# Cross attention of the second layer: VectorE's other work in smaller pieces, the values by quarters, a rough unit between two score chunks

## The chip, the cores and the metric

The kernel runs on one core of a Trainium2 chip. The metric is the device time of one execution in microseconds. Before the change the median of three runs is 3231.69 us (3223.66 to 3248.86).

## The reference

The program is a decoder of two layers on x (4 batches x 512 tokens x 256) with a context of 4 x 1024 x 256, all in float32: in each layer an attention, a cross attention and a mixture of experts, each followed by a layer norm of the sum. The change touches only the cross attention of the second layer:

```
xn = _layernorm(x, ln_gamma, ln_beta)
q = (xn @ w_q).reshape(B, SQ, 16, 64)
k, v = jnp.split(context @ w_kv, 2, axis=-1)     # each B, 1024 keys, 16 heads, 64
scores = jnp.einsum('bqhd,bkhd->bhqk', q * SCALE, k)
attn = jax.nn.softmax(scores, axis=-1)
out = jnp.einsum('bhqk,bkhd->bqhd', attn, v).reshape(B, SQ, INNER) @ w_out + b_out
x = _layernorm(x + out * jnp.tanh(gate[0]))
```

## The kernel before, in words

The stage works through 32 **pairs** of heads, 8 for each of the 4 batches; pair (b, p) is pair p of batch b, and q = 8b + p counts them. For every pair there are:

- **Projections** (`project_q`, `project_k`): queries (64 columns of each of two heads, bank 7) and keys (two halves, banks 4 and 5). Products keep float32's accuracy by splitting each factor in a high part (ScalarE copies it) and a residual (VectorE subtracts it): `high_w`/`low_w` for weights, `high_x`/`low_x`, `high_ctx`/`low_ctx`, `high_q`/`low_q`, `high_k`/`low_k`. They are made two pairs ahead.
- **Rough units** (`rough`, L2933), eight per pair, one pair ahead: rough scores of 128 queries with 512 keys for both heads, in banks 4 and 5. VectorE takes their maximum (`half_maxima`, L2747) and after each odd unit joins two of them (`maxima`, L2753, c_nm). The next rough unit waits until VectorE has read the banks. TensorE transposes the maxima (`turn_maxima`, bank 7, ScalarE copies them to c_MT).
- **Score chunks** (`scores`, L2959), eight per pair, each 128 keys x 512 queries x 2 heads, in banks 0 and 1 or 2 and 3. ScalarE takes the exponential (`exps`, L2649, c_E, a ring of six). POOL adds the chunks (`add`, L2560 and L2563, c_es) for the denominators.
- **Weighted values** (`weighted`, L2972), two chunks at a time in bank 6, copied by ScalarE (`keep_av`).
- **Denominators** (bank 7, `keep_den`), their `reciprocals` (four of 128 columns) and `normalise` (L2768, c_oT) on VectorE, two pairs later.

Once per batch there are the values (`values`, L2919, `keep_v`), the output projection (`project_out`, L2994, four chunks of 128 tokens, `add_out` on VectorE), the two layer norms (`stats`, `rstd`, `apply`: L99, L103, L109, L111, L117) and the transposes of x (`turn_x`).

**The order.** Every engine runs its own list, written out by hand, and semaphores join them; nothing overtakes on an engine. A pair has four steps s = 0 to 3. TensorE's step is: rough unit `before`, chunks 2s and 2s + 1, rough unit `after`, weighted values of the step before, in step 1 the denominators, rough unit `last` (step 3), and then the step's extra work: a values unit, a transpose of x, an output chunk. Step 3 ends with the projections. The rough units of the steps are

```
ROUGH = ((None, 0, None), (1, 2, None), (3, 4, None), (5, 6, 7))
```

VectorE's step is: the half maxima of the step's rough units, reciprocals, `normalise(q - 2)` (step 0), `low_w(q + 2)` (step 1), output sums, residuals of x and context (pair 6), the norms (step 1 of pairs 2 to 5) and in step 3 the residuals of queries and keys. Values units have 128 keys x 512 columns: half 1 in pairs 0 to 3 (banks 7 and 4), half 0 of the next batch in pair 7 (banks 4, 5 and 7), and half 0 of batch 0 in the prologue. The four output chunks of the batch before stand in pair 1 (banks 4, 4, 7, 5). SyncE's queue loads weights (after `low_w`) and context (after `low_ctx`); no other engine's queue carries a load in the loop.

Of the kernel before, what the change touches and what calls it, by code (L numbers as in the profile page):

```python
# [76 lines left out]
class Norm:  # L77
# [16 lines left out]
    def stats(self, g, dve, b, of=None):  # L94

        for t in range(TC):
            if of is None:
                dve.wait_ge(self.sum_ready, b * TC + t + 1)
            dve.bn_stats(self.st[:, t, :], self.t[:, t, :] if of is None else of(t)).then_inc(self.stats_ready, 1)  # L99
# [13 lines left out]
    def apply(self, dve, out, b, of=None):  # L113

        dve.wait_ge(self.rs_ready, b + 1)
        for t in range(TC):
            dve.tensor_scalar(out(t), self.t[:, t, :] if of is None else of(t), self.mv[:, t, 0:1], self.rs[:, t:t + 1],  # L117
                              ALU.subtract, ALU.mult).then_inc(self.x_ready, 1)
# [2312 lines left out]
def l1_cross_attention(nc, g, ctx_t, ln_gamma, ln_beta, w_q_d, w_kv_d, w_out_d, b_out, gate):  # L2431
# [8 lines left out]
    with ExitStack() as c:  # L2440
# [67 lines left out]
        def out_chunks(b, p, s):  # L2508

            if p == 1 and b >= 1 and s < 3:  # L2510
                return (((0, 4),), ((1, 4), (2, 7)), ((3, 5),))[s]
            return ()
# [35 lines left out]
        def _(pool):  # L2548
# [15 lines left out]

            def residual(b):
# [8 lines left out]
            for q in range(LAST):  # L2574
                b, p = divmod(q, NP)
                for k in range(1, NS):
                    add(q, k)
                    if k == 5 and p == 2 and b >= 1:
                        ln.rstd(g, pool, b - 1)
                    if k == 5 and p == 4 and b + 1 < B:  # L2580
                        pre.rstd(g, pool, b + 1)
                if p == 0 and b >= 1:
                    residual(b - 1)
            residual(B - 1)
# [3 lines left out]
        def _(act):  # L2588
# [37 lines left out]
            def keep_v(b, half, n, at):  # L2626
                m = NS * (2 * b + half) + n
                act.wait_ge(v_ready, m + 1)
                if b >= 1:
                    act.wait_ge(av_ready, 4 * (NP * (b - 1) + 4 * half + 4))  # L2630
                act.activation(V[:, n, half * 512:half * 512 + 512], bank[:, at, :], ACT.Copy).then_inc(V_ready, 1)
# [41 lines left out]
            for n in range(NS):  # L2673
                if n == 0:
                    act.wait_ge(wv_low, 1)
                keep_v(0, 0, n, n % 4)
# [6 lines left out]
            for q in range(GP):  # L2683
                b, p = divmod(q, NP)
                more, later = q + 1 < GP, q + 2 < GP
                for s in range(4):
                    exps(q, 2 * s)
                    exps(q, 2 * s + 1)
                    if s == 0 and q >= 1:
                        keep_av(q - 1)  # L2690
                    if s == 1:
                        if q >= 1:
                            keep_den(q - 1)
                        if later:
                            high_w(q + 2)
                    for unit in v_units(b, p, s):
                        keep_v(*unit)
                    if s == 2 and more:
                        keep_maxima(q + 1, 0)
                    if p == NP - 2 and b + 1 < B and s < 2:  # L2700
                        high_x(b + 1, s)
                        high_ctx(KC * (b + 1) + s)
# [12 lines left out]
        def _(dve):  # L2715
# [46 lines left out]
            def normalise(q):  # L2762
                b, p = divmod(q, NP)
                dve.wait_ge(rec_ready, 4 * q + 4)
                dve.wait_ge(avs_ready, q + 1)
                if p == 0 and b >= 1:
                    dve.wait_ge(out_ready, TC * b)
# [19 lines left out]
            def add_out(b, t, at):  # L2787
# [8 lines left out]
            def normed_x(b):  # L2796
                if b >= 2:
                    dve.wait_ge(ln.x_ready, TC * (b - 1))
                pre.apply(dve, lambda t: xn[:, t, :], b, lambda t: X[:, b * TC + t, :])
# [4 lines left out]
            normed_x(0)  # L2804
# [17 lines left out]
            for q in range(GP):  # L2822
                b, p = divmod(q, NP)
                more, later = q + 1 < GP, q + 2 < GP
                for s in range(4):
                    if more:
                        for u in ROUGH[s]:
                            if u is not None:
                                half_maxima(q + 1, u)
                                if u % 2:  # L2830
                                    maxima(q + 1, u // 2)
                    if s == 0 and q >= 2:
                        reciprocals(q - 2, 2)
                        reciprocals(q - 2, 3)
                        normalise(q - 2)
# [11 lines left out]
                    if s == 1 and later:  # L2847
                        low_w(q + 2)
# [288 lines left out]
```

## Time and profile before

| | |
|---|---|
| median of three runs | 3231.69 us |
| the profiled execution's own time | 3228.81 us |
| its span | 3227.1 us |
| TensorE's matmuls busy | 2734.4 us, 85% |
| VectorE, ScalarE, POOL busy | 53%, 44%, 38% |
| mean granted TensorE clock | 0.922 |
| pairs of this stage | from 1753.8 to about 2800 us |

How to read the rows below: a row of **stretches** has the stretch in us from the span's start, its length, then for PE (TensorE's matmuls), PEld (its weight loads), DVE (VectorE), ACT (ScalarE) and POOL the busy time and the count, then the granted clock (1.00 is the full one), the share of the DMA engines and GB/s. A row of **instructions in order of time** has start and duration in us, engine, line, operation, output and inputs, how many are joined, and in brackets the idle time before it and who ended that. A row of **waits** has who waited for whom, the sum in us, how often and the longest. A row of **groups** ends with busy us, mean ns of one and the idle time before.

### The profile page before, as it was taken

Reading aid. Unit: us, or ns where it says so; the run is one execution under the profiler, and the core shown is the slowest. Engines: PE = TensorE matmul, PEld = TensorE weight load, DVE = VectorE, ACT = ScalarE, POOL = GpSimd, SP = SyncE. Lnnn points to the kernel's source line nnn. Section 1 sums busy time; section 2 is a strip of 40 time slices with the busy share of each in tenths; the row PEclk is TensorE's granted clock in tenths of the full one; section 3 lists DMA queues with packets and bytes.
Section 4 is the critical chain, followed back from the end, with each engine's and each line's share of the span. In section 5 each row is a group of like instructions: output and inputs, shape, how many; then the busy total and the mean of one; then the engine's idle time right before and its main releaser. Section 6 shows DMA issues by size and latency. Waiting matters only on the chain. (4 is left out here: it accounts for less than half of the span.)

```text
span 3227.1 us, 46377 instructions
## 1 busy us (share of the span) xinstructions
PE 2734.4 (85%) x17424; PEld 1843.0 (57%) x17424; DVE 1724.1 (53%) x3038; ACT 1405.9 (44%) x2587; POOL 1234.7 (38%) x796
## 2 busy tenths in 40 slices
PE   7999999797599937888876988988988998768994
PEld 5665665565599933555544545544544554447993
DVE  3444444433455555666765676566567657632334
ACT  5867676320144414555543444334334433213441
POOL 3656565210256520111122555454545545202331
PEclk9999999897699977899988999999999999977997
DMA  2000000200377836433301000000000000005663
GB/s 79 1 1 1 1 1 1 77 1 27 121 236 233 229 99 130 84 73 67 66 5 61 11 7 24 8 7 22 9 7 17 8 7 7 27 7 169 217 216 128
DMA packets 156717, 200.90 MB, mean 62 GB/s; under 512 B 29265, under 2 KB 123729, under 8 KB 156497
## 3 DMA queue, kind: packets, MB, share of 16 engines
q1 hardware_dynamic: 146496, 175.61, 19.7%
q0 software_dynamic: 8064, 22.03, 2.2%
q8 instruction: 141, 2.31, 0.3%
q10 hardware_dynamic: 1936, 0.30, 0.1%
q14 instruction: 80, 0.65, 0.1%
HBM read 166.96 MB, written 27.79 MB: 60 GB/s over the span
## 5 line engine op out<-in xcount | busy, mean ns | idle before, releaser
L2563 POOL TENSOR_TENSOR c_es<-c_es,c_E 128x1024 f32<-128x1024 f32 x186 | 442.9, 2381 | 315.4 <-ACT c_E L2649 301.7
L2747 DVE TENSOR_REDUCE c_half_max<-bank 128x2 f32<-128x1024 f32 x256 | 312.1, 1219 | 178.2 <-PE bank L2933 177.1
L2649 ACT ACTIVATE c_E<-bank 128x1024 f32<-128x1024 f32 x256 | 248.9, 1023 | 132.0 <-PE bank L2959 132.0
L1627 PE MATMUL bank<-e_w2s,e_hT 128*128 128x256 f32 x1344 | 303.5, 379 | 0.0
L1590 ACT ACTIVATE e_hT<-bank,e_b1s 128x256 f32<-128x256 f32 x336 | 159.4, 475 | 296.3 <-PE bank L1616 296.2
L2972 PE MATMUL bank<-c_E,c_V 128*64 128x512 f32 x1024 | 270.4, 652 | 0.0
L1627 PEld LDWEIGHTS bank<-e_w2s,e_hT 128*128 128x128 f32 x1344 | 249.0, 190 | 30.5
L1694 DVE TENSOR_TENSOR e_w1l<-e_w1s,e_w1h 128x2048 fp32r<-128x2048 f32 x42 | 96.3, 2293 | 271.3 <-ACT e_w1h L1582 271.3
L2959 PE MATMUL bank<-c_q_split,c_k_split 64*128 64x512 f32 x1536 | 220.5, 391 | 0.0
L1965 POOL TENSOR_TENSOR t_A<-t_keys_r,t_wT 128x512 f32<-128x512 f32 x64 | 65.4, 1054 | 394.0 <-ACT t_wT L2041 394.0
L2933 PE MATMUL bank<-c_k_split,c_q_split 64*128 64x512 f32 x512 | 122.8, 472 | 104.2 <-DVE c_half_max L2747 92.4
L1616 PE MATMUL bank<-e_xTh,e_w1l 128*128 128x256 f32 x672 | 197.8, 294 | 10.4 <-DVE e_xTl L1689 10.1
L241 POOL TENSOR_TENSOR a_es<-a_es,a_E 128x1024 f32<-128x1024 f32 x64 | 151.9, 2373 | 132.5 <-ACT a_E L321 127.7
L318 ACT ACTIVATE a_E<-bank,a_rn 128x512 f32<-128x512 f32 x256 | 161.1, 682 | 86.8 <-PE bank L588 86.8
L1616 PE MATMUL bank<-e_xTh,e_w1h 128*128 128x256 f32 x672 | 190.1, 283 | 0.0
L1616 PE MATMUL bank<-e_xTl,e_w1h 128*128 128x256 f32 x672 | 190.1, 283 | 0.0
L2017 ACT ACTIVATE t_E<-bank,t_nmax 128x128 f32<-128x128 f32 (+3 forms) x256 | 132.9, 527 | 87.8 <-DVE t_nmax L2134 86.5
L2959 PEld LDWEIGHTS bank<-c_q_split,c_k_split 64*128 64x128 f32 x1536 | 147.8, 185 | 29.9
L2933 PEld LDWEIGHTS bank<-c_k_split,c_q_split 64*128 64x128 f32 x512 | 50.8, 187 | 193.2 <-DVE c_half_max L2747 152.4
L1649 POOL DMA_INDIRECT y_rows<-e_o,m_target x84 | 84.8, 1009 | 198.7 <-DVE e_o L1712 167.1
L2560 POOL TENSOR_TENSOR c_es<-c_E 128x1024 f32<-128x1024 f32 x31 | 73.8, 2380 | 207.5 <-ACT c_E L2649 207.5
L2972 PEld LDWEIGHTS bank<-c_E,c_V 128*64 128x64 f32 x1024 | 66.1, 144 | 125.5 <-issue 99.9
(362 smaller groups left out, 5917.5 us busy)
## 6 DMA issues: line engine op xcount, KB each, us to landing
e_w1s<-in_dram SPq DMA_DIRECT2D x42, 1024.0 KB
e_w2s<-in_dram SPq DMA_DIRECT2D x42, 1024.0 KB, 7.1
e_row<-in_dram SPq DMA_DIRECT2D x88, 128.0 KB, 6.5
e_fetched<-y_rows SPq DMA_DIRECT2D x16, 512.0 KB, 8.1
t_QS<-t_parts SPq DMA_DIRECT2D x64, 128.0 KB, 4.9
t_KS<-t_parts SPq DMA_DIRECT2D x64, 128.0 KB, 6.9
c_w_raw<-in_dram SPq DMA_DIRECT2D x64, 128.0 KB, 2.3
c_ctx<-in_dram SPq DMA_DIRECT2D x4, 1024.0 KB, 12.3
```

The costliest lines, as they stand in the source:

```text
L241: pool.tensor_tensor(into, into, chunk, ALU.add).then_inc(es_ready, 1)
L318: act.activation(E[:, m % ER, h, :], bank[:, 2 * (k % 2) + h, :], ACT.Tanh, scale=rn[:, q % 3, k, 1, h:h + 1]).then_inc(tanh_ready, 1)
L1590: act.activation(hT[:, f, :], h_bank(f), ACT.Gelu, bias=b1s[:, u, f:f + 1]).then_inc(hT_ready, 1)
L1616: i = pe.matmul(h_bank(f), w[:, u, kc, f * P:f * P + P], x[:, u, kc, :], start=(kc == 0 and n == 0), stop=(kc == KC - 1 and n == 2))
L1627: i = pe.matmul(bank[:, 4 + 2 * u + t, 0:D], hT[:, f, t * P:t * P + P], w2s[:, u, f, :], start=(f == 0), stop=(f == FC - 1))
L2017: act.activation(E[:, n % 2, h, 0:keys], bank[:, u % 3, 0:keys], ACT.Exp, bias=nmax[:, n % 2, h:h + 1], accum_out=sums[:, n % 2, h:h + 1]) ...
L2563: pool.tensor_tensor(into, into, chunk, ALU.add).then_inc(es_ready, 1)
L2649: act.activation(E[:, m % ER, :, :], src, ACT.Exp).then_inc(e_ready, 1)
L2747: dve.tensor_reduce(half_max[:, u % 4, :], bank[:, 4:6, :], AX.X, ALU.max, negate=True).then_inc(half_ready, 1)
L2933: m = pe.matmul(bank[:, 4 + h, :], QS[rows, q % 2, HI, t * P:t * P + P], KS[rows, q % 2, HI, half * 512:half * 512 + 512], start=True, sto ...
L2959: m = pe.matmul(bank[:, 2 * (k % 2) + h, :], lhs, rhs, start=(n == 0), stop=(n == 3))
L2972: m = pe.matmul(bank[DH * h:DH * h + DH, 6, :], V[:, k, p * P + DH * h:p * P + DH * h + DH], E[:, (NS * q + k) % ER, h, :], start=(k == 0) ...
```

## The change

- **Values by quarters.** A unit has 256 columns (a quarter) and two chunks of 128 keys, 12 products of 256 columns; there are four units for each quarter. Quarter 1 stands in pairs 0 and 1, quarter 2 in 2 and 3, quarter 3 in 4 and 5, and quarter 0 of the next batch in step 3 of pair 6 and steps 0 to 2 of pair 7; in the prologue only quarter 0 of batch 0. All use bank 7.
- **Output chunks** go to steps 1 and 2 of pair 1 and steps 0 and 1 of pair 2, all in bank 7.
- **TensorE's step** has values, output chunk and transposes of x ahead of the weighted values. In steps 1 to 3 the rough unit `after` stands between the two chunks.
- **POOL** takes over `normalise` (after the addition of chunk 3, in pair 1 of chunk 1) and `low_ctx` (in pair 6).
- **ScalarE's step** has values' copies and the copies of x and context right behind the exponentials, and `high_w` in step 0.
- **VectorE**: `low_w` goes to step 0, the third reciprocal to the end of step 3 of the pair before, and the norms are cut in pieces by `stats_of`, `aggregate` and `apply_one`: statistics of x in pair 0, of the sum in pairs 2 and 3, normalisation of the sum in pairs 4 (three tiles) and 5 (one), of x in pair 5, steps 1 and 2 (two each).

```diff
 def v_units(b, p, s):
-    if p < 4 and s in (0, 2):
-        return ((b, 1, 2 * p + s // 2, 7 if s == 0 else 4),)
-    if p == NP - 1 and b + 1 < B and s < 3:
-        return tuple((b + 1, 0, n, at) for n, at in zip(((0, 1, 2), (3, 4, 5), (6, 7))[s], (4, 5, 7)))
+    if p < 2 and (p, s) in ((0, 0), (0, 1), (0, 2), (1, 0)):
+        return ((b, 1, p * 3 + s),)
+    if p in (2, 3) and (p, s) in ((2, 2), (3, 0), (3, 1), (3, 2)):
+        return ((b, 2, (p - 2) * (1 + s)),)
+    if p in (4, 5) and s in (0, 2):
+        return ((b, 3, 2 * (p - 4) + s // 2),)
+    if b + 1 < B and (p, s) in ((6, 3), (7, 0), (7, 1), (7, 2)):
+        return ((b + 1, 0, (p - 6) * (1 + s)),)
...
+def out_chunk(b, p, s):
+    return {(1, 1): 0, (1, 2): 1, (2, 0): 2, (2, 1): 3}.get((p, s)) if b >= 1 else None
...
 # POOL
+    def normalise(q):
+        b, p = divmod(q, NP)
+        pool.wait_ge(rec_ready, 4 * q + 4)
+        pool.wait_ge(avs_ready, q + 1)
+        if p == 0 and b >= 1:
+            pool.wait_ge(out_ready, TC * b)
+        pool.tensor_tensor(oT[:, p, :], avs[:, q % 2, :], rec[:, :], ALU.mult).then_inc(oT_ready, 1)
+    def low_ctx(n):
+        b, kc = divmod(n, KC)
+        pool.wait_ge(cs_high, n + 1)
+        pool.tensor_tensor(CS[:, LO, kc, :], ctx_raw[:, :], CS[:, HI, kc, :].bitcast(F32), ALU.subtract).then_inc(cs_low, 1)
...
     for k in range(1, NS):
         add(q, k)
-        if k == 5 and p == 2 and b >= 1:
+        if q >= 2 and k == (1 if p == 1 else 3):
+            normalise(q - 2)
+        if p == NP - 2 and b + 1 < B and k in (1, 3):
+            low_ctx(KC * (b + 1) + k // 2)
+        if k == 5 and p == 3 and b >= 1:
             ln.rstd(g, pool, b - 1)
-        if k == 5 and p == 4 and b + 1 < B:
+        if k == 5 and p == 0 and b + 1 < B:
             pre.rstd(g, pool, b + 1)
...
 # ScalarE
     exps(q, 2 * s)
     exps(q, 2 * s + 1)
+    for unit in v_units(b, p, s):
+        keep_v(*unit)
+    if p == NP - 2 and b + 1 < B and s < 2:
+        high_x(b + 1, s)
+        high_ctx(KC * (b + 1) + s)
+    if s == 0 and later:
+        high_w(q + 2)
     if s == 0 and q >= 1:
         keep_av(q - 1)
     if s == 1:
         if q >= 1:
             keep_den(q - 1)
-        if later:
-            high_w(q + 2)
...
 # VectorE
+    def norms(b, p, s):
+        if b >= 1 and s == 1:
+            if p in (2, 3):
+                ln.stats_of(dve, b - 1, 2 * (p - 2))
+                ln.stats_of(dve, b - 1, 2 * (p - 2) + 1)
+            if p == 3:
+                ln.aggregate(g, dve, b - 1)
+            if p == 4:
+                norm_out(b - 1, (0, 1, 2))
+            if p == 5:
+                norm_out(b - 1, (3,))
+        if b + 1 < B:
+            if (p, s) == (0, 1):
+                stats_of_x(b + 1)
+            if (p, s) == (5, 1):
+                normed_x(b + 1, (0, 1))
+            if (p, s) == (5, 2):
+                normed_x(b + 1, (2, 3))
...
+    t = out_chunk(b, p, s)
+    if t is not None:
+        add_out(b - 1, t)
     if s == 0 and q >= 2:
-        reciprocals(q - 2, 2)
         reciprocals(q - 2, 3)
-        normalise(q - 2)
+    if s == 0 and later:
+        low_w(q + 2)
...
-    if s == 1 and later:
-        low_w(q + 2)
-    for t, at in out_chunks(b, p, s):
-        add_out(b - 1, t, at)
     if p == NP - 2 and b + 1 < B and s < 2:
         low_x(b + 1, s)
-        low_ctx(KC * (b + 1) + s)
+    norms(b, p, s)
     if s == 3 and later:
         low_q(q + 2)
         low_k(q + 2, 0)
         low_k(q + 2, 1)
+    if s == 3 and 1 <= q < LAST:
+        reciprocals(q - 1, 2)
...
 # TensorE
-def values(b, half, s, at):
+def values(b, quarter, s, at=7):
+    if quarter == 0 and s == 0:
+        pe.wait_ge(cs_low, KC * b + KC)
     wait_bank(at)
-    for n, (kc, (i, j)) in enumerate(itertools.product(range(KC), TERMS)):
-        m = pe.matmul(bank[:, at, :], CS[:, i, kc, s * P:s * P + P], wv[:, j, kc, half * 512:half * 512 + 512],
-                      start=(n == 0), stop=(n == 5))
+    for k in range(2):
+        keys = slice((2 * s + k) * P, (2 * s + k) * P + P)
+        for n, (kc, (i, j)) in enumerate(itertools.product(range(KC), TERMS)):
+            m = pe.matmul(bank[:, at, k * 256:k * 256 + 256], CS[:, i, kc, keys], wv[:, j, kc, quarter * 256:quarter * 256 + 256],
+                          start=(n == 0), stop=(n == 5))
...
     scores(q, 2 * s)
+    if more and s >= 1:
+        rough(q + 1, after)
     scores(q, 2 * s + 1)
-    if more:
+    if more and s == 0:
         rough(q + 1, after)
+    for unit in v_units(b, p, s):
+        values(*unit)
+    t = out_chunk(b, p, s)
+    if t is not None:
+        project_out(b - 1, t)
+    if p == NP - 2 and b + 1 < B and s < 2:
+        turn_x(b + 1, s)
     if s >= 1:
         weighted(q, s - 1)
     elif q >= 1:
         weighted(q - 1, 3)
     if s == 1 and q >= 1:
         denominators(q - 1)
-
     if more and last is not None:
         rough(q + 1, last)
-    for unit in v_units(b, p, s):
-        values(*unit)
-    if p == NP - 2 and b + 1 < B and s < 2:
-        turn_x(b + 1, s)
-    for t, at in out_chunks(b, p, s):
-        project_out(b - 1, t, at)
```

## Rows read from the trace of the kernel before

**Rows 1.** Stretches of the four batches, from the first pair's start to the last's.
```profile
1753.80:2000.20 246.40, 221.34 (x1197) 124.06 (x1196) 161.70 (x177) 108.71 (x148) 134.92 (x58) 0.97 0.05 14
2000.20:2277.00 276.80, 243.11 (x1274) 137.87 (x1273) 176.95 (x200) 110.06 (x150) 138.17 (x61) 0.95 0.04 12
2277.00:2549.60 272.60, 238.50 (x1273) 136.81 (x1272) 176.58 (x200) 109.95 (x150) 138.34 (x61) 0.97 0.04 10
2549.60:2773.70 224.10, 195.53 (x1061) 110.58 (x1060) 152.44 (x162) 87.07 (x117) 120.84 (x53) 0.98 0.02 7
```

**Rows 2.** Waits of PE in the same 1019.9 us.
```profile
PE bank L2933 <- DVE c_half_max L2747: 92.4, 41, 7.2
PE bank L2942 <- DVE c_q_split L2742: 9.8, 26, 0.4
PE bank L2933 <- ACT c_V L2631: 7.8, 16, 0.6
```

**Rows 3.** Instructions in order of time, PE: weighted values usually, and after a long wait.
```profile
2022.42 1.94 PE L2972 MATMUL bank<-c_E,c_V 128*64 128x512 f32 x8
...
2126.52 0.79 PE L2933 MATMUL bank<-c_k_split,c_q_split 64*128 64x512 f32 x2 [7.17 <-DVE c_half_max L2747]
2127.24 3.68 PE L2972 MATMUL bank<-c_E,c_V 128*64 128x512 f32 x8
```

**Rows 4.** Instructions in order of time, VectorE, pairs (1,0) and (1,3).
```profile
2020.45 1.23 DVE L2747 TENSOR_REDUCE c_half_max<-bank 128x2 f32<-128x1024 f32 x1 [1.43 <-PE bank L2933]
...
2118.26 1.51 DVE L2727 TENSOR_TENSOR c_w_split<-c_w_raw,c_w_split 128x512 fp32r<-128x512 f32 x1 [2.66 <-ACT c_w_split L2607]
2119.69 5.55 DVE L117 TENSOR_SCALAR X<-c_ln_sum,c_ln_mean_var,c_ln_rstd 128x256 f32<-128x256 f32 x4
2125.16 1.21 DVE L2747 TENSOR_REDUCE c_half_max<-bank 128x2 f32<-128x1024 f32 x1
```

**Rows 5.** Instructions in order of time, POOL, pair (1,3).
```profile
2114.32 4.89 POOL L2563 TENSOR_TENSOR c_es<-c_es,c_E 128x1024 f32<-128x1024 f32 x2 [2.68 <-ACT c_E L2649]
2119.57 4.88 POOL L2563 TENSOR_TENSOR c_es<-c_es,c_E 128x1024 f32<-128x1024 f32 x2 [0.35 <-ACT c_E L2649]
```

**Rows 6.** Stretches of the pairs (1,0) and (1,3).
```profile
2000.23:2029.88 29.65, 27.10 (x152) 15.29 (x151) 20.03 (x21) 13.16 (x18) 19.07 (x8) 1.00 0.03 9
2105.90:2143.30 37.40, 29.39 (x151) 15.76 (x150) 24.70 (x25) 13.16 (x18) 16.62 (x7) 0.91 0.03 7
```

**Rows 7.** Instructions in order of time, PE: two output chunks, three values units.
```profile
2045.75 7.17 PE L2994 MATMUL bank<-c_w_out,c_oT 128*128 128x256 f32 x32
...
2244.94 4.42 PE L2919 MATMUL bank<-c_wv,c_ctx_split 128*128 128x512 f32 x18
```

**Rows 8.** A stretch of the experts' stage, in which PE issues products of 256 columns.
```profile
1002.90:1008.30 5.40, 5.40 (x48) 5.40 (x47) 2.96 (x10) 3.33 (x7) 2.62 (x4) 1.00 1.00 359
```

**Rows 9.** Instructions in order of time, PE: a rough unit, two chunks, a rough unit.
```profile
2019.90 0.50 PE L2933 MATMUL bank<-c_k_split,c_q_split 64*128 64x512 f32 x2 [0.47 <-ACT c_V L2631]
2020.24 0.40 PE L2959 MATMUL bank<-c_MT,c_ones_r 64*128 64x512 f32 x2
...
2021.16 0.41 PE L2959 MATMUL bank<-c_MT,c_ones_r 64*128 64x512 f32 x2
...
2022.08 0.41 PE L2933 MATMUL bank<-c_k_split,c_q_split 64*128 64x512 f32 x2
```

**Rows 10.** Instructions in order of time, POOL, pair (1,0), step 3.
```profile
2022.48 4.91 POOL L2563 TENSOR_TENSOR c_es<-c_es,c_E 128x1024 f32<-128x1024 f32 x2 [3.75 <-ACT c_E L2649]
```

**Rows 11.** Instructions in order of time, ScalarE, pair (1,6).
```profile
2210.29 0.78 ACT L2613 ACTIVATE c_xnT<-bank,c_gam_bet 128x512 f32<-128x512 f32 x1
...
2211.64 1.04 ACT L2601 ACTIVATE c_ctx_split<-c_ctx_raw 128x1024 fp32r<-128x1024 f32 x1
```

**Rows 12.** The tile c_ctx_raw: time of its load until it has landed.
```profile
DMA to landing us min/median/max: 3.3/3.5/4.1
```

**Rows 13.** A stretch of batch 3 with five short waits in a pair.
```profile
2715.00:2745.00 30.00, 25.45 (x142) 13.86 (x143) 23.12 (x23) 12.00 (x16) 18.14 (x8) 1.00 0.00 1
```

More of the change, by code:

```diff
@@ L96, in stats, with stats_of, aggregate @@
         for t in range(TC):
-            if of is None:
-                dve.wait_ge(self.sum_ready, b * TC + t + 1)
-            dve.bn_stats(self.st[:, t, :], self.t[:, t, :] if of is None else of(t)).then_inc(self.stats_ready, 1)
+            self.stats_of(dve, b, t, of)
+        self.aggregate(g, dve, b)
+    def stats_of(self, dve, b, t, of=None):
+        if of is None:
+            dve.wait_ge(self.sum_ready, b * TC + t + 1)
+        dve.bn_stats(self.st[:, t, :], self.t[:, t, :] if of is None else of(t)).then_inc(self.stats_ready, 1)
+    def aggregate(self, g, dve, b):
         for t in range(TC):
@@ L113, in apply, with apply_one @@
     def apply(self, dve, out, b, of=None):
+        for t in range(TC):
+            self.apply_one(dve, out, b, t, of)
+    def apply_one(self, dve, out, b, t, of=None):
         dve.wait_ge(self.rs_ready, b + 1)
-        for t in range(TC):
-            dve.tensor_scalar(out(t), self.t[:, t, :] if of is None else of(t), self.mv[:, t, 0:1], self.rs[:, t:t + 1],
-                              ALU.subtract, ALU.mult).then_inc(self.x_ready, 1)
+        dve.tensor_scalar(out(t), self.t[:, t, :] if of is None else of(t), self.mv[:, t, 0:1], self.rs[:, t:t + 1],
+                          ALU.subtract, ALU.mult).then_inc(self.x_ready, 1)
 def l0_attention(nc, g, x, norm_w, wq, wkv, wo, q_gamma_t, k_gamma_t):
@@ L2583, in _ @@
                     residual(b - 1)
+            normalise(LAST - 2)
             residual(B - 1)
@@ L2624, in high_k, with keep_v @@
                 act.activation(KS[:, q % 2, HI, half * 512:half * 512 + 512], bank[:, 4 + half, :], ACT.Copy).then_inc(k_high, 1)
-            def keep_v(b, half, n, at):
-                m = NS * (2 * b + half) + n
+            def keep_v(b, quarter, n, at=7):
+                m = 4 * (4 * b + quarter) + n
                 act.wait_ge(v_ready, m + 1)
                 if b >= 1:
-                    act.wait_ge(av_ready, 4 * (NP * (b - 1) + 4 * half + 4))
-                act.activation(V[:, n, half * 512:half * 512 + 512], bank[:, at, :], ACT.Copy).then_inc(V_ready, 1)
+                    act.wait_ge(av_ready, 4 * (NP * (b - 1) + 2 * quarter + 2))
+                act.activation(V[:, 2 * n:2 * n + 2, quarter * 256:quarter * 256 + 256],
+                               bank[:, at, :].rearrange("p (k n) -> p k n", k=2), ACT.Copy).then_inc(V_ready, 1)
             def keep_maxima(q, k):
@@ L2672, in _ @@
             high_k(0, 1)
[L2673 to L2676, printed above, removed]
+            act.wait_ge(wv_low, 1)
+            for n in range(4):
+                keep_v(0, 0, n, n)
             high_w(1)
@@ L2803, in _ @@
             low_w(0)
-            normed_x(0)
+            normed_x(0, range(TC))
             dve.wait_ge(wv_high, 1)
@@ L2986, in denominators, with project_out @@
                 taken[7] = (dn_ready, q + 1)
-            def project_out(b, t, at):
+            def project_out(b, t, at=7):
                 if t == 0:
@@ L3017, in _ @@
             for u in range(NS):
-                values(0, 0, u, u % 4)
+                if u % 2 == 0:
+                    values(0, 0, u // 2, u // 2)
                 rough(0, u)
```

36 lines of the change are left out of this document (10 added, 26 removed).

## The prediction

> **What bounds the kernel now.** I first read the four batches of this stage as stretches. They take 1019.9 us of the span, and TensorE is busy for 898.5 of them, so it idles for 121.4; VectorE and POOL are busy for two thirds and a half [rows 1]. The reader is to see an engine that is nearly the bound and loses time in gaps. The waits of TensorE say where: 92.4 us in 41 waits lie ahead of a rough unit whose banks VectorE has not reduced yet, 9.8 ahead of the second transpose of maxima (VectorE has not read the query bank), 7.8 behind copies of values that use bank 4 [rows 2], and the rest is under 4 us each. The granted clock is a second loss: its means of 0.97, 0.95, 0.97 and 0.98, with levels 1.0 and 0.5, put some 68 us at the lower level (twice the missing share of each batch), at most 34 us of lost work [rows 1]. Its price in one place: after a wait of 7.17 us the four attention chunks take 3.68 us, where they take 1.94 otherwise, 1.74 more [rows 3].
>
> **Why VectorE is late.** Its own list and POOL's, side by side, answer this. The weight residual of pair (1,3) sits in VectorE's order ahead of a half maximum, waits 2.66 us for ScalarE's copy, starts at 2118.26 and ends at 2119.77, 0.56 after POOL's two additions end (2114.32 + 4.89) [rows 4, 5]. The four normalisations behind it take 5.55 us, and POOL adds from 2119.57 to 2124.45 meanwhile [rows 4, 5]. So a VectorE operation that reads and writes SBUF alone waits for the end of the POOL operation that is running, and a chain of POOL operations lets about one of them in at each boundary. The half maxima (from PSUM) don't suffer: 1.21 to 1.23 us either way [rows 4].
>
> **A pair without waits.** Pair (1,0) has 27.10 us of TensorE work in 29.65 [rows 6]; it holds two values units, and three in a row take 4.42 us, 1.45 each after the overlap of the ends [rows 7]. That leaves 24.2 us for the bare pair. Two output chunks take 7.17, so 3.5 each [rows 7]. Check on batch 1: 8 x 24.2 + 16 x 1.45 + 4 x 3.5 + 1.2 (transposes of x) = 232.0; with the idle time 276.8 - 243.1 = 33.7 and some 11 for the lower clock it is the 276.8 measured [rows 1].
>
> **The change, part by part.**
> Values by quarters: 12 products of 256 columns replace 6 of 512. TensorE issues 48 such products of 256 in 5.40 us elsewhere in this kernel, 0.113 each [rows 8], so 12 take 1.35 plus the ends: I take 1.45 again, nothing. Bounds: 0 and, were weight loads to show, 0.1 x 64 units = 6 us. A batch's stretch keeps 16 units (12 of its own and 4 of the next one). Four units leave the prologue, where the half maxima set the pace (saves 0.3), and come back in batch 3, 4 x 1.45 = 5.8 us, counted below.
> Bank 7 for values and output chunks: the 7.8 us of waits on bank 4 go, because a chain of weighted values (1.9 us) now stands between the unit and the next use of bank 7.
> Weight copy and residual to step 0: they are done before the first additions of step 1 keep POOL busy; the 2.66 us of idling ahead of a half maximum go.
> Second rough unit between the chunks, in steps 1 to 3: this is the part that costs. A rough unit starts at 2019.90, its half maximum at 2020.45 and takes 1.23 [rows 4, 9]; the next rough unit starts 0.15 after a half maximum ends (2125.16 + 1.21 against 2126.52) [rows 3, 4]. So two rough units cannot start closer than 0.55 + 1.23 + 0.14 = 1.92 us. Before, two chunks lay between (2019.90 to 2022.08, 2.18, no wait); now one does, 0.34 + 0.92 = 1.26 [rows 9]. It waits 0.65 us in each of 3 steps of 31 pairs: 93 x 0.65 = **60 us of new waits**. Bounds: 0.55 if the semaphore is a little faster, 0.75 with the restart. What it buys is time for VectorE after the second half maximum: the residuals, norms and reciprocals have 2.8 us or more until the next rough unit. A bare pair becomes 24.2 + 1.95 = 26.15.
> Normalisation and context residual to POOL: two additions of 1024 columns take 4.91 us, 2.45 each [rows 10], so I put 512 columns at 1.2 and the context at 2.4 (nearest row, bounds 1.0 and 1.8 for the former). POOL then has 7 x 2.45 + 1.2 = 18.4 of 26 us used, so it doesn't bound. VectorE loses 0.87 us per pair from step 0.
> As a separate remark: the Trainium skill, GPSIMD Engine Reference, Engine selection, puts element-wise work on VectorE, since GpSimd is about twice as slow with two inputs. By that the normalisation would be 1.4 to 1.8 us, and the sum would be 1 to 3 us longer.
> VectorE's norms in pieces: in pair 4, step 1, three normalisations stand behind the second half maximum, which ends at 1.92 + 0.55 + 1.23 = R + 3.7 (R: first rough unit of the step). POOL starts 2022.48 - 2019.90 = 2.5 after R [rows 9, 10] and is busy until R + 8.65 with two additions and the new normalisation, so they get in at 4.95, 7.45 and 8.65; the next half maximum is 2.3 us late. Pair 5 has the same with three (+2.4, in batch 0 only two, +1.1; in batch 3 one, 0). The other pieces (statistics) aren't blocked.
> Pair 6 stays bad. ScalarE makes the copies of x and of the context before that of the weights: from 2210.29 to the end of the context copy it is 2.4 us [rows 11]. It starts behind the exponentials of step 0, some 3.2 us after the pair's start (two chunks of 0.92, then 1 us and the latencies), so the context copy ends at 5.6 and the weight copy (0.6) at 6.1. POOL starts the context residual at 5.6 and holds until 8.1; the weight residual follows, POOL takes the next addition until 10.6, and the residual of x gets in then. The half maximum that the second rough unit needs ends at 12.4 instead of 6.5: +6.0. In steps 2 and 3 the second context residual blocks a joining of maxima (c_nm) on VectorE in the same way: +1.2. So 7.2 in each of three batches; bounds 2.5 (POOL gives way) and 9.
> Pair 2 of batch 0 and pair 6 of batch 3 have nothing in step 0 to cover the weight residual: +1.4 each.
> The loads: the weight load is issued earlier and has time; the context's second load waits for POOL's residual (8.1) and lands before ScalarE wants it (14), with 3.5 us for such a load [rows 12].
>
> **The sum.** Batches 1 and 2: 8 x 26.15 + 23.2 + 14.0 + 1.2 + 2.3 + 2.4 + 7.2 + 2.7 for the clock after the long wait and some in pairs 4 and 5 = 262.2 each, against 276.8 and 272.6. Batch 0: 209.2 - 2.8 (the first pair has nothing to finish) + 23.2 + 1.2 + 1.4 + 1.1 + 7.2 + 1.7 = 242.2 against 246.4. Batch 3: 6 x 26.15 + 17.4 + 14.0 + 2.3 + 0.5 + 25 for its pair 6 = 216.1 against 224.1 [rows 1]. Together 982.7 against 1019.9: 37 us less. The profiled execution took 3228.8 us, so 3191.5; the median of the runs is 2.9 above it, so **3194 us**, 1.2% under 3231.7. About 1% is what a measurement of this kernel can tell from no change; that bound is at 3199.
>
> **Rivals.**
> (a) POOL's share is worse than I have it. Each extra POOL operation is one more that a VectorE operation can meet. If one more boundary is missed in half of the 31 pairs at 2.4 us each, 34 to 37 us go: 3229, no change. For: the 5.55 us of [rows 4]. Against: in steps 2 and 3 POOL's chain ends before the next half maximum. Chance 0.25.
> (b) POOL's share is better: VectorE gets in, and the 2.3, 2.4, 7.2 and the clock loss mostly stay away. That is 42 us at most: 3152 to 3180. Chance 0.17.
> (c) Slower: the clock. Three short waits in every pair could bring one stretch at the lower level in each, in place of the few after long waits. At 1.74 each [rows 3] it is 31 x 1.74 = 54 us less some 8 already counted: 3240, and with two stretches in some pairs 3270. It decides from 21 of 31 pairs on. Against: in a stretch of batch 3 with five short waits per pair, 4.55 us of 30 idle, the granted clock is 1.00 throughout [rows 13].
> The Trainium skill, TensorE: Matmul & The Clock Gate, on a second failure mode in its part on oscillation, tells of a kernel whose TensorE idled briefly between groups often enough for the clock to swing between its levels; the trace of batch 3 speaks against it here. Chance 0.08.
> (d) The new waits of 0.65 aren't there, because something else separates the rough units anyway: 60 us more gain, 3134. The arithmetic of [rows 9] leaves no room for it. Chance 0.05.
> The forecast itself keeps 0.45, with 3175 to 3212 as its own range.
>
> **How the numbers follow.** Faster by over 1%: 0.6 of the forecast's 0.45 (0.27), nearly all of (b) and (d) (0.21): 0.48. Slower by over 1%: part of (c), and of mishaps in pair 6: 0.07. Same: 0.45. The range leaves out (d) and the far ends of (b) and (c): 3155 to 3232.
>
> **What would show it.** The waits of rough units on half maxima should number over 100 instead of 41, with 93 near 0.65 us; the longest should stand in pair 6, near 6.5 us; pair (1,0), now with three values units, should take 30.5 us and pair (1,3) 30.5 instead of 37.4 [rows 6]; waits for copies of values should be gone; the granted clock of the batches should be 0.98 or more. If the pairs without norms take over 31 us, the 0.65 is too small; if pair 6 takes under 33 us, the blocking by POOL is overrated.

## The result, and the profile after

The changed kernel takes **3220.02 us** (median of 18 runs, 3206.75 to 3227.37), the one before 3241.2 us (18 runs beside them); the ratio is 0.9931, with an interval from 0.9914 to 0.9949. So it is faster by 0.7%, 21 us by the medians. The prediction had 37 us. The range holds the time, the forecast's own range (to 3212) does not.

The four batches as stretches, and then the stretch ahead of the first pair; columns as in [rows 1].

```profile
1765.31:2011.98 246.67, 223.96 (x1293) 131.05 (x1292) 153.07 (x169) 111.19 (x148) 147.15 (x66) 0.98 0.05 14
2011.98:2277.07 265.09, 242.10 (x1369) 143.84 (x1369) 162.69 (x190) 112.46 (x150) 153.62 (x71) 0.97 0.04 13
2277.07:2543.50 266.43, 243.50 (x1369) 144.89 (x1368) 163.23 (x190) 112.41 (x150) 153.60 (x71) 0.97 0.04 11
2543.50:2737.82 194.32, 182.63 (x1038) 109.41 (x1038) 115.11 (x136) 81.03 (x108) 111.13 (x51) 0.99 0.03 8
...
1720.00:1765.31 45.31, 29.27 (x114) 21.36 (x114) 23.78 (x36) 13.02 (x20) 2.34 (x2) 0.64 0.19 58
```

The last stretch of batch 3 leaves out its pair 6, 24.1 us in both kernels. With it the loop takes 996.6 us, 23.3 less than the 1019.9 of [rows 1]. Batch 0 has gained nothing (246.4 before), batches 1 to 3 have gained 11.7, 6.2 and 5.7. The profiled execution took 3219.23 us, 9.6 less than the one before. Its ledger, by the first and last instruction of each part: stages ahead of this one, whose code is the same, +5.9; the prologue 39.80 us against 34.24, +5.6; the loop -23.3; all behind it +2.0. So beside the loop, one term of the change seems to have gone the other way; how much of its 5.6 us is the change's is looked at below.

TensorE's waits in the loop:

```profile
PE bank L2981 <- DVE c_half_max L2776: 78.4, 93, 6.4
PE bank L2990 <- DVE c_nm L2782: 1.9, 1, 1.9
PE bank L3007 <- ACT c_MT L2666: 0.5, 1, 0.5
```

Against [rows 2] the sum for rough units has fallen only from 92.4 to 78.4 us, but its kind has changed: 41 waits became 93. The waits for the values' copies and for the query bank are gone. What the 93 are is plain in pair (1,0), TensorE in order of time (L2981 is now `rough`, L3007 `scores`, L2967 `values`, L3020 `weighted`):

```profile
2017.76 0.50 PE L2981 MATMUL bank<-c_k_split,c_q_split 64*128 64x512 f32 x2
2018.09 0.39 PE L3007 MATMUL bank<-c_MT,c_ones_r 64*128 64x512 f32 x2
2018.32 0.86 PE L3007 MATMUL bank<-c_q_split,c_k_split 64*128 64x512 f32 x6
2019.67 0.50 PE L2981 MATMUL bank<-c_k_split,c_q_split 64*128 64x512 f32 x2 [0.49 <-DVE c_half_max L2776]
2019.98 0.42 PE L3007 MATMUL bank<-c_MT,c_ones_r 64*128 64x512 f32 x2
2020.21 0.89 PE L3007 MATMUL bank<-c_q_split,c_k_split 64*128 64x512 f32 x6
2021.03 1.69 PE L2967 MATMUL bank<-c_wv,c_ctx_split 128*128 128x256 f32 x12
```

The two rough units start 1.91 us apart, as the arithmetic of [rows 4, 9] said (1.92). The reader is to see one thing more: from the first rough unit to the work behind the second chunk it is 2021.03 - 2017.76 = 3.27 us, where the order before took 2022.42 - 2019.90 = 2.52 [rows 3, 9]. The step costs **0.75 us**, though the bracket shows 0.49. A recorded wait is not the whole price of a wait.

### The profile page after: what moved, and what is told of

The parts are those of the page before. It is cut to its first block and busy times, and to the rows that moved or that the text cites. A ratio compares the mean times of both kernels' runs of the same rounds, so it can differ in the third digit from the quotient of the medians.

```text
span 3217.3 us, 47150 instructions
## 1 busy us (share of the span) xinstructions
PE 2756.1 (86%) x17808; PEld 1878.8 (58%) x17808; DVE 1668.5 (52%) x3002; ACT 1415.4 (44%) x2587; POOL 1289.2 (40%) x832
## 5 line engine op out<-in xcount | busy, mean ns | idle before, releaser
L2679 ACT ACTIVATE c_E<-bank 128x1024 f32<-128x1024 f32 x256 | 259.0, 1026 | 223.2 <-PE bank L3007 215.7
L1636 PEld LDWEIGHTS bank<-e_w2s,e_hT 128*128 128x128 f32 x1344 | 249.0, 190 | 30.5
L3020 PE MATMUL bank<-c_E,c_V 128*64 128x512 f32 x1024 | 251.6, 612 | 0.0
L3007 PE MATMUL bank<-c_q_split,c_k_split 64*128 64x512 f32 x1536 | 226.9, 397 | 0.0
L2981 PE MATMUL bank<-c_k_split,c_q_split 64*128 64x512 f32 x512 | 127.6, 489 | 84.2 <-DVE c_half_max L2776 84.1
L2981 PEld LDWEIGHTS bank<-c_k_split,c_q_split 64*128 64x128 f32 x512 | 51.5, 186 | 205.5 <-DVE c_half_max L2776 125.0
L3007 PEld LDWEIGHTS bank<-c_q_split,c_k_split 64*128 64x128 f32 x1536 | 156.3, 188 | 22.7
L330 ACT ACTIVATE a_E<-a_E 128x1024 f32<-128x1024 f32 x128 | 135.5, 1059 | 4.1
```

The lines of the kernel that those rows point to most:

```text
L330: act.activation(E[:, m % ER, :, :], E[:, m % ER, :, :], ACT.Exp, scale=CLAMP * DH ** -0.5).then_inc(e_ready, 1)
L1636: i = pe.matmul(bank[:, 4 + 2 * u + t, 0:D], hT[:, f, t * P:t * P + P], w2s[:, u, f, :], start=(f == 0), stop=(f == FC - 1))
L2679: act.activation(E[:, m % ER, :, :], src, ACT.Exp).then_inc(e_ready, 1)
L2981: m = pe.matmul(bank[:, 4 + h, :], QS[rows, q % 2, HI, t * P:t * P + P], KS[rows, q % 2, HI, half * 512:half * 512 + 512], start=True, sto ...
L3007: m = pe.matmul(bank[:, 2 * (k % 2) + h, :], lhs, rhs, start=(n == 0), stop=(n == 3))
L3020: m = pe.matmul(bank[DH * h:DH * h + DH, 6, :], V[:, k, p * P + DH * h:p * P + DH * h + DH], E[:, (NS * q + k) % ER, h, :], start=(k == 0) ...
```

## The experiments

**1. The second rough unit back behind both chunks, all else as changed.**

```
     scores(q, 2 * s)
-    if more and s >= 1:
-        rough(q + 1, after)
     scores(q, 2 * s + 1)
-    if more and s == 0:
+    if more:
         rough(q + 1, after)
```

> The changed kernel with one thing put back: in steps 1 to 3 the second rough unit stands behind both chunks again. Theory (the wait between the chunks is a net cost): the 0.49 us waits and the restart that goes with each vanish, 0.75 us in 93 steps, so about 65 to 70 us less than the changed kernel: some 3153 us, ratio to the kernel before 0.973; a pair with three values units takes 28.7 us instead of 30.95; pairs 4 and 5 keep their long waits. Rival (the place between the chunks is needed, since VectorE would be late without it): the waits come back elsewhere, waits of rough units sum to 80 us or more again, and the time is that of the changed kernel or above, ratio 0.99 to 1.00.

Measured: 3152.43 us, ratio **0.9725** (0.9696 to 0.9754). Pair (1,0) takes 28.93 us instead of 30.96, the loop 937.7 instead of 996.6. TensorE in a step of this kernel, and its waits in the loop:

```profile
2002.12 0.50 PE L2981 MATMUL bank<-c_k_split,c_q_split 64*128 64x512 f32 x2
...
2002.70 0.85 PE L3007 MATMUL bank<-c_q_split,c_k_split 64*128 64x512 f32 x6
2003.39 0.39 PE L3007 MATMUL bank<-c_MT,c_ones_r 64*128 64x512 f32 x2
...
2004.32 0.40 PE L2981 MATMUL bank<-c_k_split,c_q_split 64*128 64x512 f32 x2
2004.64 0.62 PE L2967 MATMUL bank<-c_wv,c_ctx_split 128*128 128x256 f32 x3
```
```profile
PE bank L2981 <- DVE c_half_max L2776: 33.5, 13, 5.5
PE bank L2990 <- DVE c_q_split L2771: 10.0, 26, 0.7
```

Here it is 2.52 us again. 80 of the 93 waits are gone, and a wait of 0.4 us for the query bank has come back in nearly every pair. So the changed kernel holds a gain of 2.7% and gives back 2.1 points of it with this one move: 67.6 us by the medians. Pairs 4 and 5 keep their long waits, as expected.

**2. The kernel before, with that move alone.** The same two lines, the other way, in the kernel before.

```
+    if more and s >= 1:
+        rough(q + 1, after)
     scores(q, 2 * s + 1)
-    if more:
+    if more and s == 0:
```

> The kernel before with only this part of the change: the second rough unit of steps 1 to 3 between the two chunks. Theory (net cost): 0.75 us in each of 93 steps, less where VectorE was late anyway (some 20 steps): 45 to 60 us slower, ratio 1.014 to 1.019. Rival (the place gives VectorE the time it lacks): the waits of 2.5 to 7 us in pairs 2 to 6 shrink by more than is lost, ratio under 1.00.

Measured: 3304.61 us, ratio **1.0189** (1.016 to 1.0218); 87 waits of rough units with 127.4 us in this stage. The square is full: before 1, the move alone 1.0189, the rest alone 0.9725, both 0.9931. The move costs 0.019 on one side and 0.021 on the other, which is the same within the intervals, so no action of it and the rest on each other shows: it buys nothing that the rest needs. The rival of experiment 2 is refuted too.

**3. Half maxima over 256 of the 512 keys.** Is it VectorE's 1.23 us that sets the pace?

```
-    dve.tensor_reduce(half_max[:, u % 4, :], bank[:, 4:6, :], AX.X, ALU.max, negate=True).then_inc(half_ready, 1)
+    dve.tensor_reduce(half_max[:, u % 4, :], bank[:, 4:6, 0:256], AX.X, ALU.max, negate=True).then_inc(half_ready, 1)
```

> The changed kernel, but the half maxima are taken over 256 of the 512 keys of each rough unit (the rough maximum then comes from half of the keys; the softmax only uses it as an offset). Theory (the wait between the chunks is the length of VectorE's reduction, 0.55 + 1.23 + 0.14 against 1.42 of work): the reduction falls to about 0.7 us, more than the 0.49 us of wait, so the wait goes in all 93 steps and with it 0.7 us each: some 3150 us, ratio 0.970 to 0.975. Rival (the wait is latency between the engines, whatever the reduction takes): waits of 0.49 us stay, the long ones shrink a little, ratio 0.988 to 0.993.

Measured: 3159.65 us, ratio 0.9753 (0.9735 to 0.977), just above the 0.970 to 0.975 expected and some 10 us above the time named. The same step of TensorE:

```profile
1990.34 0.50 PE L2981 MATMUL bank<-c_k_split,c_q_split 64*128 64x512 f32 x2
1990.67 0.39 PE L3007 MATMUL bank<-c_MT,c_ones_r 64*128 64x512 f32 x2
1990.90 0.86 PE L3007 MATMUL bank<-c_q_split,c_k_split 64*128 64x512 f32 x6
1991.71 0.50 PE L2981 MATMUL bank<-c_k_split,c_q_split 64*128 64x512 f32 x2
...
1993.07 1.70 PE L2967 MATMUL bank<-c_wv,c_ctx_split 128*128 128x256 f32 x12
```

No wait is left in this step (11 of the long ones are left in the stage), and still it is 1993.07 - 1990.34 = 2.73 us, not 2.52. This splits the 0.75: **0.54 us are the wait for VectorE, 0.21 us are the order itself**. The rough unit between the chunks starts 0.81 us after the six products ahead of it, where the next products start 0.69 after the same six in experiment 1 (2002.70 to 2003.39); the values behind the second chunk start 0.82 after its six products, against 0.70 there. So about half of the 0.21 us lies behind each chunk; no run shows why. That the order costs something without a wait is what the expectation left out.

**4. Values of batch 0 in the prologue.** Quarters 0 and 1 there, a unit ahead of every rough unit as before, and none of quarter 1 in pairs 0 and 1 of batch 0 (ScalarE's copies follow).

```
-    if p < 2 and (p, s) in ((0, 0), (0, 1), (0, 2), (1, 0)):
+    if b >= 1 and p < 2 and (p, s) in ((0, 0), (0, 1), (0, 2), (1, 0)):
...
-    if u % 2 == 0:
-        values(0, 0, u // 2, u // 2)
+    values(0, u // 4, u % 4, u % 4)
```

> The changed kernel, but batch 0's quarters 0 and 1 of the values are both made in the prologue, one unit ahead of each of its eight rough units (as many units as the kernel before had there); pairs 0 and 1 of batch 0 have none. Theory (the prologue lost 5.6 us because every second rough unit has nothing to stand behind: waits of 1.4 us and the lower clock): the prologue goes back to 34 us and the loop is shorter by 4 units of 1.62 us, together 10 to 12 us less than the changed kernel, ratio to before 0.989 to 0.990. Rival (the 5.6 us were chance of one execution, and the units only move): 0 to 2 us.

Measured: 3216.05 us, ratio 0.9913 (0.9885 to 0.9942), about 4 us less than the changed kernel where 10 to 12 were expected, **a miss**; the intervals of the two kernels overlap (0.9914 to 0.9949 for the changed one), so even the 4 us are not clear of noise. The prologue went to 37.1 us, not back to 34.2: its eight rough units no longer wait, but query and key projections at its end take 2.84 and 3.30 us, where the kernel before shows 1.61 and 2.88. (The kernel of experiment 2 has the same prologue as the one before and shows 36.7 us and 2.75 and 3.38; more on this below.) And in pair 0 the values units had been cover: without them a rough unit waits 1.41 us and the next 2.29. The prologue of the changed kernel, TensorE, shows what the units had covered there:

```profile
1738.96 0.50 PE L2981 MATMUL bank<-c_k_split,c_q_split 64*128 64x512 f32 x2
1740.95 0.49 PE L2981 MATMUL bank<-c_k_split,c_q_split 64*128 64x512 f32 x2 [1.48 <-DVE c_half_max L2776]
1741.37 2.17 PE L2967 MATMUL bank<-c_wv,c_ctx_split 128*128 128x256 f32 x12
...
1746.41 2.91 PE L2967 MATMUL bank<-c_wv,c_ctx_split 128*128 128x256 f32 x12
```

Every second rough unit has nothing ahead of it and waits 1.42 to 1.48 us, and the values unit behind it then runs in part at the lower of the two clock levels: 2.17 and 2.91 us instead of 1.6 to 1.7, at a granted clock of 0.73 and 0.51.

**5. ScalarE copies the weights first in pair 6.**

```
+    if s == 0 and later:
+        high_w(q + 2)
     if p == NP - 2 and b + 1 < B and s < 2:
         high_x(b + 1, s)
         high_ctx(KC * (b + 1) + s)
-    if s == 0 and later:
-        high_w(q + 2)
```

> The changed kernel with two copies of ScalarE swapped in pair 6, step 0: that of the weights ahead of those of x and context. Theory (VectorE's weight residual meets POOL's context residual and its SBUF-only operations then wait for POOL's operations to end): the residuals of weights and x get in before POOL starts the context at 6.2 us, the wait of 6.37 us in pair 6, step 1 falls to about 2, and with the clock 4.5 to 6 us are saved in each of three batches: 13 to 18 us less than the changed kernel, ratio 0.988 to 0.989. Rival (the wait comes from ScalarE's copies, not from POOL): the wait falls by the 0.6 us of one copy or not at all, ratio 0.993.

Measured: 3206.22 us, ratio 0.9884 (0.9856 to 0.9913). The time fell by 13.8 us, as expected, the mechanism holds only in part: in the trace pair 6 is 2.3 to 2.9 us shorter in each of three batches, 7.8 us together. The other 6 us are in no row, so that the number fits is in part luck. Pair 6 of the changed kernel first, VectorE and POOL in pair (1,6):

```profile
2214.59 2.49 DVE L2756 TENSOR_TENSOR c_w_split<-c_w_raw,c_w_split 128x512 fp32r<-128x512 f32 x1 [1.55 <-ACT c_w_split L2636]
2217.01 2.82 DVE L2761 TENSOR_TENSOR c_x_split<-c_xnT,c_x_split 128x512 fp32r<-128x512 f32 x1
...
2214.18 2.35 POOL L2587 TENSOR_TENSOR c_ctx_split<-c_ctx_raw,c_ctx_split 128x1024 fp32r<-128x1024 f32 x1
2216.49 2.79 POOL L2574 TENSOR_TENSOR c_es<-c_es,c_E 128x1024 f32<-128x1024 f32 x1
```

Both residuals take 0.69 us when POOL rests (in pair (1,6) of the kernel before the weights' one does so at 2221.34). Here each ends 0.55 us after a POOL operation ends: 2217.08 against 2216.53, 2219.83 against 2219.28. TensorE's rough unit waits 6.37 us for them. With the weights first:

```profile
2213.60 1.80 DVE L2756 TENSOR_TENSOR c_w_split<-c_w_raw,c_w_split 128x512 fp32r<-128x512 f32 x1
2215.32 2.83 DVE L2761 TENSOR_TENSOR c_x_split<-c_xnT,c_x_split 128x512 fp32r<-128x512 f32 x1
...
2215.26 2.34 POOL L2587 TENSOR_TENSOR c_ctx_split<-c_ctx_raw,c_ctx_split 128x1024 fp32r<-128x1024 f32 x1 [0.41 <-ACT c_ctx_split L2630]
```

The wait fell to 4.07 us, not to 2: POOL started the context residual 0.06 us before VectorE could start that of x, and VectorE waited it out. One POOL operation was saved instead of two. The rival, that ScalarE's copies are the cause, would have taken 0.6 us off the wait at most, and 2.3 are gone.

**6. POOL's additions over 64 of 512 columns of each head (chunks 2 to 7).** Is it the length of POOL's operations that VectorE waits for?

```
-    pool.tensor_tensor(into, into, chunk, ALU.add).then_inc(es_ready, 1)
+    pool.tensor_tensor(into[:, :, 0:64], into[:, :, 0:64], chunk[:, :, 0:64], ALU.add).then_inc(es_ready, 1)
```

> The changed kernel, but POOL's additions of the chunks 2 to 7 cover 64 of the 512 columns of each head (the denominators are incomplete for the rest); every wait and every other operation stays. Theory (VectorE's operations on SBUF alone wait until the POOL operation under way has ended): in pairs 4 and 5, step 1, the waits of 2.74 us fall to the 0.49 of every other pair, though VectorE's three normalisations are the same instructions; they take about 0.9 us together instead of 5.29. In pair 6 the wait of 6.37 loses about 2 us (the addition), what the context residual costs stays. 20 to 25 us less than the changed kernel, ratio 0.985 to 0.987. Rival (the normalisations take 1.8 us each by themselves): waits and durations as they are, ratio 0.993.

Measured: 3189.99 us, ratio 0.9843 (0.9828 to 0.9858), 30 us less than the changed kernel where 20 to 25 were expected. It leaves out most of the sums for the denominators, so it is a probe and no kernel to use. VectorE's three normalisations in pair (1,4) of the changed kernel, with POOL beside them, and then those of this one (an addition now takes 0.46 us):

```profile
2153.28 5.29 DVE L126 TENSOR_SCALAR X<-c_ln_sum,c_ln_mean_var,c_ln_rstd 128x256 f32<-128x256 f32 x3
...
2152.25 4.89 POOL L2574 TENSOR_TENSOR c_es<-c_es,c_E 128x1024 f32<-128x1024 f32 x2 [2.71 <-ACT c_E L2679]
2157.10 1.32 POOL L2582 TENSOR_TENSOR c_oT<-c_avs,c_rec 128x512 f32<-128x512 f32 x1
```
```profile
2137.88 1.05 DVE L126 TENSOR_SCALAR X<-c_ln_sum,c_ln_mean_var,c_ln_rstd 128x256 f32<-128x256 f32 x3
```

5.29 us became 1.05, and pairs 4 and 5 lost their extra wait and the lower clock behind it: pair (1,5) went from 33.08 to 29.32 us. Pair (1,0), without normalisations, stayed at 30.94: the wait between the chunks has nothing to do with POOL. In pair 6 the context residual kept its width, and 4.5 us of wait stayed.

**7. Experiments 1, 4 and 5 together.**

> The changed kernel with three things together: second rough unit behind both chunks, batch 0's quarters 0 and 1 in the prologue, weight copy first in pair 6. Theory (the parts are separate losses and add up): the ratio 0.9725 of the first alone less 0.001 to 0.002 for the prologue and 0.002 to 0.003 for pair 6: 0.968 to 0.970, some 3140 us. Rival (they hide one another): 0.972 to 0.973.

Measured: 3137.25 us, ratio 0.9676 (0.9663 to 0.9689). The edits are the three diffs above, and their gains add up: 67.6, 4.0 and 13.8 are 85 us, and it is 83. What sticks out now are the pairs with norms: (1,4) and (1,5) take 31.78 and 31.68 us, each with a wait of 2.58, where pair (1,0) takes 28.95 with one values unit more.

**8. The same, with the norms at the end of a pair.** All four normalisations of the sum go behind the last residual of pair 3, those of x behind that of pair 4. POOL rests there.

```
-            if p == 4:
-                norm_out(b - 1, (0, 1, 2))
-            if p == 5:
-                norm_out(b - 1, (3,))
...
-            if (p, s) == (5, 1):
-                normed_x(b + 1, (0, 1))
-            if (p, s) == (5, 2):
-                normed_x(b + 1, (2, 3))
...
     if s == 3 and later:
         low_q(q + 2)
         low_k(q + 2, 0)
         low_k(q + 2, 1)
+    if s == 3 and p == 3 and b >= 1:
+        norm_out(b - 1, range(TC))
+    if s == 3 and p == 4 and b + 1 < B:
+        normed_x(b + 1, range(TC))
```

> The kernel of e5 with the normalisations moved: all four tiles of the sum at the end of pair 3's step 3, all four of x at the end of pair 4's step 3, where POOL has no addition under way. Theory (what they cost was the wait for POOL, not their own 0.27 us): pairs 4 and 5 lose the long wait and the lower clock after it, 2 to 3.5 us each in batches 1 and 2: 12 to 18 us less than e5, ratio 0.963 to 0.965. Rival (they only move the wait to pairs 4 and 5's step 0 by delaying the first half maximum): e5's time.

Measured: **3119.74 us, ratio 0.9622** (0.9603 to 0.9641), the best of all: 3.8% under the kernel before and 3.1% under the changed one. VectorE and POOL at the end of pair (1,3):

```profile
2110.24 1.38 DVE L126 TENSOR_SCALAR X<-c_ln_sum,c_ln_mean_var,c_ln_rstd 128x256 f32<-128x256 f32 x4
...
2112.15 2.38 POOL L2571 TENSOR_TENSOR c_es<-c_E 128x1024 f32<-128x1024 f32 x1 [5.74 <-ACT c_E L2679]
```

Four normalisations take 1.38 us, in the 5.74 us in which POOL has nothing to add; in [rows 4] the same four took 5.55. Pairs (1,4) and (1,5) take 27.28 and 27.29 us. Batches 1 to 3 as stretches, the last without its pair 6:

```profile
1985.02:2224.20 239.18, 233.38 (x1370) 140.73 (x1370) 155.97 (x190) 110.37 (x150) 153.72 (x71) 0.99 0.05 14
2224.20:2463.43 239.23, 233.41 (x1369) 140.88 (x1368) 155.91 (x190) 110.38 (x150) 153.70 (x71) 0.99 0.04 12
2463.43:2641.99 178.56, 176.30 (x1037) 107.65 (x1036) 112.51 (x136) 79.58 (x108) 111.16 (x51) 1.00 0.03 8
```

TensorE idles 5.8 us in 239, where [rows 1] have 33.7 in 277; POOL is as busy as in the changed kernel. What is left is pair 6 (31.7 to 32.9 us, a wait of 3.2) and the first pairs of batch 0.

## Why the prediction was right or wrong

**Right: what bounds, and what the move costs in kind.** More than 100 waits were forecast, 93 of them in the steps' middle; there are 93 in the loop, three in each pair, and none beside them. The rough units stand 1.91 us apart (1.92 forecast). The move is the part that costs: experiments 1 and 2 give 62 to 68 us for it, the prediction had 60. The remaining parts were worth 89 us (3241 to 3152); the prediction's 37 + 60 = 97.

**Wrong: the step that sized the middle wait.** The mechanism held, the term was too small. It was put at 0.65 us, between bounds of 0.55 and 0.75, and was 0.75: the upper bound, "with the restart". Experiment 3 shows its parts, 0.54 of wait and 0.21 of order that no bracket shows. Over 93 steps that is 9.3 of the 13.9 us that the loop's forecast of 982.7 lacks to 996.6. The bound had been worked out; the value was taken from the middle although the rows gave no reason to.

**Wrong: the prologue.** "Four units leave, saves 0.3" was +5.6 in the profiled executions. That the half maxima set the pace there was right, and it was the reason why nothing could be saved: a unit that leaves turns into a wait of the same length. Not seen was that the work behind such a wait can run at the lower clock: 2.17 and 2.91 us for a unit; from 1738.96 to 1756.61 the granted clock is 0.69. From the first unit to the transposes the stretch grew from 16.2 to 19.3 us. This part the change did, since the waits are its own.

Another 1.9 us came in the transposes and projections behind, 0.6 ahead, and these two are not shown to be the change's. Experiment 2 has the prologue of the kernel before, without any such wait, and its rough units and values take what they took there; but the projections took longer. First the kernel before, then experiment 2:

```profile
1749.56 1.61 PE L2901 MATMUL bank<-c_x_split,c_w_split 128*128 128x512 f32 x6 [0.57 <-ACT c_MT L2636]
1751.00 2.88 PE L2911 MATMUL bank<-c_ctx_split,c_w_split 128*128 128x512 f32 x12
...
1750.43 2.75 PE L2901 MATMUL bank<-c_x_split,c_w_split 128*128 128x512 f32 x6 [0.56 <-ACT c_MT L2636]
1752.98 3.38 PE L2911 MATMUL bank<-c_ctx_split,c_w_split 128*128 128x512 f32 x12
```

From the first projection to the first pair it is 4.26 us in the kernel before and 5.86 in experiment 2; the changed kernel and its seven variants have 5.8 to 6.6. The granted clock of these stretches is 1.00 and 0.71. So the 34.2 us of the kernel before are one good execution: the same code took 36.7 in experiment 2, and against that the change costs 3.1 us. (The three others with the changed prologue, experiments 1, 5 and 6, take 38.2 to 40.0.) What decides the clock there is **open**. It is also a reason why experiment 4 missed: its 37.1 us are what eight units give in experiments 7 and 8 too (37.0 and 37.1), so the 34 us that it was to come back to were no fair mark.

**Wrong: the first pair.** It was to be 2.8 us shorter than others of its kind, and took 31.41 us, 3.7 more than the 27.7 of the sum. 0.45 of it is common to all pairs with three units (below). The rest: a rough unit that waits 2.17 us behind the weight residual, which in other pairs hides behind the weighted values of the pair before, 1.7 us more than the usual 0.49, and about 1.5 us of lower clock after it (a granted clock of 0.60 from 1773.00 to 1777.30). The prediction priced exactly this in pair 2 of batch 0 (+1.4, and it is +1.4) and forgot that the first pair is of the same sort.

**Right in sum, wrong in parts: values by quarters.** A unit that stands alone takes 1.62 us from start to start; the 1.45 came from three in a row [rows 7]. It is where it stands and not the quarters: a unit of 512 columns alone, ahead of a rough unit, took 1.60 in the kernel before (2626.55 to 2628.15). The bare pair is then 23.9, not 24.2, and since a batch has two units per pair on average nothing changes in a batch, but pair (1,0) with three is 30.96, not 30.5. All fits: 23.9 + 3 x 0.75 + 3 x 1.62 = 31.0. Pair (1,3) shows 30.94.

**Right: what POOL does to VectorE.** Pairs 4: a wait of 2.74 = 0.49 + 2.25, forecast 2.3. Pair 5 of batch 0: +0.9, forecast +1.1. Pair 6: 6.37 us, forecast near 6.5; it takes 36.8 to 37.5 us, and the 33 us under which the blocking would have been overrated is far. The 1.2 us for its steps 2 and 3 did not come: their waits are 0.49 and 0.48 in batch 1. In their place stands the clock behind the long wait. From 2221.11 to 2228.51 TensorE does in 7.4 us, at a granted clock of 0.60, what takes about 4.7 elsewhere: 2.7 us, as much as the sum had for the clock in a whole batch. In four of the pairs 4 and 5 the clock cost 1.4 us more after such a wait ((1,5), (2,4), (2,5), (3,4)); pair (1,4) has the same wait of 2.74 and lost none, at a granted clock of 1.00. The granted clock is 0.98, 0.97, 0.97 and 0.99, a little under the "0.98 or more".

The step as it was worded, "a VectorE operation that reads and writes SBUF alone waits", is too wide. In the changed kernel four statistics (L103) take 1.40 us and reciprocals 0.94 each while POOL adds, as they do without it; the differences of two SBUF tiles (L2756, L2761), the joining of maxima (L2782, 0.16 or 1.07 us) and the normalisations (L126) are the ones that wait. The Trainium skill, SBUF — State Buffer, SBUF: two separate sides, tells this as a port pair that VectorE and GpSimd lock for a whole instruction, and that VectorE needs for two inputs in SBUF, against an operation of GpSimd that reads SBUF, or for its two-port mode. The traces agree: 5.29 against 1.05 us when POOL's operations are short, 1.38 for four when POOL rests. The normalisations have only one large input; that they wait because they run in the two-port mode is shown by no run.

**The rivals.** (a), no change because each pair loses a further boundary, names a time near the one measured, but not by its mechanism: the pairs without norms carry the 0.49 us waits alone. (b) is refuted for the changed kernel by the waits of 2.74 and 6.37 us in pairs 4 to 6. (c) did not come in the loop: the granted clocks of its batches are no lower than before, and pairs with three waits of 0.49 us alone have 30.93 to 30.97 us where they hold three units, the sum without a clock term. What it feared came in the prologue, where the waits are 1.42 to 1.48 us. (d) is refuted by the 93 waits and by experiments 1 to 3.

By the medians the gain is 21 us where 37 were forecast, 16 short. In the trace the loop lacks 13.9 us to its forecast (9.3 of them the middle wait) and the prologue 5.9, of which up to 2.4 are the good execution of the kernel before. That is 20 us. The profiled executions differ from the medians by parts that are no one's doing, like the 5.9 us ahead of the stage in unchanged code (2.0 more lie behind it), so the sum cannot be closed better than to a few us.

## What to carry to other kernels

Between two fillings of a buffer, count the whole turn (fill, semaphore, reduction, semaphore) and put at least that much other work between them on the filling engine; here 1.91 us wanted two chunks and got one. When a wait's price has to be guessed from a recorded idle time, take the distance between starts, which also holds what the order costs, and take the upper bound unless a row speaks for less; here that would have been the measured 0.75. Put VectorE's two-input and normalising work into the stretch in which POOL rests: that alone turned 5.29 us for three into 1.38 for four, where cutting it in pieces had not. And before a few us of a prologue are put down to a change, look at a second execution of the same code.

## What was not expected of the hardware

- The place of a small group of products costs time even without any wait: 2.73 us with the rough unit between the chunks, 2.52 for the same work with it behind them (experiments 1 and 3).
- The lower clock does not follow from the length of one wait. In the prologue of the changed kernel four waits of 1.42 to 1.48 us, one about every 5 us, go with units of 2.17 and 2.91 us and a granted clock of 0.69. In experiment 3 the four waits there are 0.88 to 0.95 us, the units behind them take 1.69 or 1.70, the granted clock is 1.00, and the prologue takes 34.0 us. In the loop a wait of 2.74 us was followed by the lower clock in pair (1,5) and not in pair (1,4), and 0.49 us three times per pair did nothing.
- Two engines can miss each other by little: in experiment 5 POOL's operation starts 0.06 us before VectorE's, and VectorE's takes 2.83 us instead of 0.69. That an order the other way round would have saved the 2.1 us is likely by these rows, and no run shows it.
